# One keys-and-values-only tile, another instruction order and bank map in the second block, and one operation per rotary sine product

**Profile.** How to read it: one execution, slowest core, us unless ns; L and a number is a source line. 1 busy time by engine, 2 the same in 40 slices (tenths; PEclk the granted TensorE clock), 3 DMA queues, 4 the chain that set the end, 5 groups by cost and what they waited for, 6 DMA issues and landing times. The chain is left out here.

```text
span 2072.7 us, 88356 instructions; the slowest of 8 cores (2061.8 to 2072.7 us)
## 1 busy us (share of the span) xinstructions
PE 1969.4 (95%) x32727; PEld 1687.9 (81%) x32727; DVE 1771.3 (85%) x4304; ACT 1674.3 (81%) x3218; POOL 1735.5 (84%) x2196
## 2 busy tenths in 40 slices
PE   5999999999999999999999999999999789897887
PEld 3788888888888888888888888888886567776776
DVE  4999899998999999999999999999973679777884
ACT  3798888898889989889988988898984368776774
POOL 5899888998889989899889998899970489877873
PEclk8999999999999999999999999999998999999998
DMA  6111212112121121211212112211210021121110
GB/s 170 38 43 48 74 41 61 51 41 74 47 63 43 42 81 38 64 51 42 74 47 63 43 42 81 59 43 51 69 42 23 1 61 40 54 83 60 48 50 25
DMA packets 70220, 112.52 MB, mean 54 GB/s; under 512 B 10043, under 2 KB 39619, under 8 KB 68390
## 3 DMA queue, kind: packets, MB, share of 16 engines
q1 hardware_dynamic: 69798, 106.87, 18.1%
HBM read 46.93 MB, written 0.13 MB: 23 GB/s over the span
## 5 line engine op out<-in xcount | busy, mean ns | idle before, releaser
L1252 POOL TENSOR_TENSOR qk<-raw,scratch 128x512 f32<-128x512 f32 x468 | 599.6, 1282 | 55.1 <-PE bank L349 39.1
L1291 POOL TENSOR_TENSOR qk<-qk,inv 128x512 f32<-128x512 f32 x468 | 479.3, 1046 | 0.2 <-POOL inv L1279 0.2
L638 ACT ACTIVATE scratch<-bank 128x512 f32<-128x512 f32 x468 | 268.0, 595 | 164.5 <-PE bank L339 144.9
L337 PE MATMUL bank<-w_hi,x_hi 128*128 128x512 f32 x702 | 333.2, 475 | 18.9 <-issue 7.6
L938 DVE TENSOR_TENSOR scratch<-bank,tab 128x256 f32<-128x256 f32 x936 | 345.7, 411 | 3.6 <-POOL tab L1238 1.0
L947 DVE TENSOR_REDUCE sums<-scratch 128x8 f32<-128x512 f32 x468 | 317.3, 680 | 12.4 <-ACT scratch L638 8.9
L928 DVE TENSOR_TENSOR raw<-bank,tab 128x512 f32<-128x512 f32 x468 | 318.5, 683 | 0.4 <-ACT scratch L638 0.3
L1297 POOL TENSOR_TENSOR scratch<-scratch,rinv 128x512 f32<-128x512 f32 x234 | 243.1, 1043 | 74.2 <-DVE rinv L970 45.7
L627 ACT ACT_TABLE_LOAD x230 | 295.1, 1283 | 6.6 <-issue 2.5
L349 PE MATMUL bank<-identf,qk 128*128 128x128 f32 x1872 | 285.6, 278 | 14.1 <-POOL qk L1291 6.8
L696 ACT ACTIVATE pT<-bank 64x512 f32<-64x512 f32 x468 | 276.4, 591 | 9.2 <-PE bank L349 3.9
(11 more groups left out here) (157 smaller groups left out, 3676.6 us busy)
## 6 DMA issues: line engine op xcount, KB each, us to landing
v_area<-v_area SPq DMA_DIRECT2D x234, 192.0 KB, 3.2
wraw<-w_qkv_dram SPq DMA_DIRECT2D x11, 1536.0 KB, 8.0
v_area<-v_area SPq DMA_DIRECT2D x105, 128.0 KB, 2.3
trig_sb<-trig_dram SPq DMA_DIRECT2D x96, 128.0 KB, 3.1
wo<-w_o_dram SPq DMA_DIRECT2D x12, 512.0 KB, 4.6
w<-w_dram SPq DMA_DIRECT2D x12, 341.0 KB
w<-w_dram SPq DMA_DIRECT2D x12, 128.0 KB
xm<-x_t_dram SPq DMA_DIRECT2D x4, 256.0 KB, 7.5
```

Source lines behind the costliest of these rows:

```text
L337: nc.tensor.matmul(out[:, :], hi, w_part(w_hi, a.L, k), start=True, stop=False)
L1252: nc.gpsimd.tensor_tensor(qk[:, i, :], cosp[:, i, :], sinp[:, i, :], ALU.add).then_inc(rope_done[i], 1)
L1291: nc.gpsimd.tensor_tensor(heads(qk[:, i, :]), heads(qk[:, i, :]), per_head(rnorm[:, i, :]), ALU.mult).then_inc(norm_done[i], 1)
```

**Starting point.**

| | us |
|---|---|
| median of 3 runs | 2075.59 |
| lowest and highest | 2075.14, 2077.22 |
| the profiled execution, its time | 2074.47 |
| its span on the slowest core (core 0) | 2072.7 |
| spans of the 8 cores | 2061.8 to 2072.7 |
| busy on core 0: TensorE (PE) | 1969.4 (95%) |
| VectorE (DVE) | 1771.3 (85%) |
| ScalarE (ACT) | 1674.3 (81%) |
| GpSimd (POOL) | 1735.5 (84%) |

**Computes.**

```python
def attn_layer(x, Wqkv, qs, ksc, Wo):
    q, k, v = split_heads(x @ Wqkv)                  # 3 x 1024 columns
    q = l2norm(q) * qs
    k = l2norm(k) * ksc
    q = q * cos * scale + rotate_half(q) * sin * scale      # rotate_half: (x1, x2) -> (-x2, x1)
    k = k * cos / scale + rotate_half(k) * sin / scale
    return local_attention(q, k, v) @ Wo             # keys of the own window and of the one before
...
for i in range(6):
    x = attn_layer(shift_tokens(x), ...) + x
    x = ffn_layer(shift_tokens(x), ...) + x          # layer norm, 128 -> 682, a * gelu(gate), 341 -> 128
...
x = x + 0.5 * block(layernorm(x))
x = x + full_attention(layernorm(x))
x = x + 0.5 * block(layernorm(x))
```

**Change tried.** Three things.

- The first of the four tiles in the third layer of the second block only makes keys and values: its query projections, query transposes, scores, softmax, values product, output projection, layer norm and FFN are left out, since no later layer reads that tile. The loops number such a tile apart (`count`, `m`), and the operations after attention now go by a `Unit`, which here is one tile (`UNIT = 1`), so their shapes stay as they were.
- In the second block, each engine's list (`layer_step`) has another order, and the bank map of its four tiles is another one. In the first block, the six weight chunks of the next layer are rounded and split three tiles later in the layer than before.
- In both blocks, each rotary sine product, before two VectorE operations of 128x256 (one for each half of a head), is one of 128x512 that reads the two halves in swapped order.

```diff
-        CHUNKS_AT = {1 + k: (k,) for k in range(W_CHUNKS)}
+        CHUNKS_AT = {4 + k: (k,) for k in range(W_CHUNKS)}
...
-                 [Banks(qk=[0, 5, 7, 6], v=[6, 4], q=[7, 2], k=[0, 0], s=[4, 5], p=[1, 2], o=[2, 0], y=6, mean=0, var=0, spread=2, gate=2, up=2, down=4),
...
+                 [Banks(qk=[0, 1, 5, 5], v=[0, 7], q=[0, 0], k=[2, 2], s=[1, 5], p=[2, 4], o=[5, 3], y=1, mean=5, var=4, spread=2, gate=3, up=6, down=4),
...
+        KEYS_ONLY = {(DEPTH + DEPTH // 2 - 1, TILES - QT)}
...
+        FOR_KEYS = ("round_x", "rest_of_x", "tables", "floor_sums", "refine", "log_sums", "first_guess",
+                    "transpose_k", "place_k", "halo", "project_v", "place_v", "carry_v", "next_trig")
+
+        def needed(tile, op, *part):
+            if not tile.keys_only or op.__name__ in FOR_KEYS:
+                return True
+            by_chunk = ("project_qk", "squares", "cosine", "sine", "sum_squares", "rotate", "normalise_qk")
+            return op.__name__ in by_chunk and part[0] >= HALVES
...
         def run(tile, op, *part):
-            if tile is not None:
+            if tile is not None and needed(tile, op, *part):
                 op(tile, *part)
...
             def layer_step(s, at):
-                run(at[3][2], p_times_v)
-                run(at[3][3], project_v, 0)
-                run(at[3][1], ffn_down)
-                run(at[3][2], project_out)
-                run(at[3][3], project_v, 1)
-                run(at[2][1], project_qk, 0)
...
+                run(at[8][2], ffn_gate)
+                run(at[8][2], ffn_up)
+                run(at[8][3], p_times_v)
+                run(at[7][0], transpose_k, 0)
+                run(at[7][0], transpose_q, 1)
+                run(at[7][0], project_v, 1)
...
             def squares(a, i):
                 done(act, qk_done[i], a)
-                if i >= 2:
+                if i >= 2 and not a.keys_only:
                     done(act, ssq_done[i - 2], a)
+                elif i >= 2:
+                    before(act, ssq_done[i], a)
                 else:
...
-                tb = tab[:, i // 2 * 2 + 1, :]
-                half = DH // 2
-                for o in range(2):
-                    last = nc.vector.tensor_tensor(
-                        heads(sinp[:, i, :])[:, :, o * half:(o + 1) * half],
-                        heads(banks[a.bank.qk[i]][:, :])[:, :, (1 - o) * half:(2 - o) * half],
-                        over_heads(tb[:, o * half:(o + 1) * half], half), ALU.mult)
-                last.then_inc(sin_done[i], 1)
+                halves = heads(banks[a.bank.qk[i]][:, :]).rearrange("p h (o d) -> p h o d", o=2)
+                table = tab[:, i // 2 * 2 + 1, :].rearrange("p (o d) -> p o d", o=2).unsqueeze(1)
+                nc.vector.tensor_tensor(heads(sinp[:, i, :]).rearrange("p h (o d) -> p h o d", o=2), halves[:, :, ::-1, :],
+                                        table.broadcast_to([P, HEADS_PER_HALF, 2, DH // 2]), ALU.mult)\
+                    .then_inc(sin_done[i], 1)
```

More of the change, by code:

```diff
@@ L273, in schedule @@
                         j = (t - layers[0][0]) % len(BANKS[blk])
-                        now[t] = At(blk * DEPTH + l, n, tiles, t, before.get(t) if l else None, BANKS[blk][j],
-                                    X_LAST_USE[blk][j])
+                        L = blk * DEPTH + l
+                        if (L, t) in KEYS_ONLY:
+                            unit = None
+                        else:
+                            with_unit = [i for i in tiles if (L, i) not in KEYS_ONLY]
+                            unit = Unit(L, u, with_unit, t, UNIT, BANKS[blk][j])
+                            u += 1
+                        now[t] = At(L, n, m, tiles, t, before.get(t) if l else None, BANKS[blk][j],
+                                    X_LAST_USE[blk][j], unit)
+                        m += unit is not None
                         n += 1
@@ L278, in schedule @@
                     before = now
+            turns = [(L, j) for L in range(DEPTH) for j in range(TILES // UNIT)]
             entries = [a for now in of_layer[:DEPTH] for a in now.values()]
-            turns = [(L, j) for L in range(DEPTH) for j in range(TILES)]
             ends = [None] * (STAGES - 1)
@@ L290, in bass_macaron @@
         STEPS, TURNS, TILE_STEPS = schedule()
+        LAST_UNIT = [max(a.unit.n for a in TILE_STEPS if a.L // DEPTH == blk and a.unit) for blk in range(2)]
         LAST_N = [max(a.n for a in TILE_STEPS if a.L // DEPTH == blk) for blk in range(2)]
-        LAST_OF = {a.L: a.n for a in TILE_STEPS if a.last}
+        LAST_OF = {a.L: a for a in TILE_STEPS if a.last}
         def w_part(ring, L, k):
@@ L309, in run, with count, after @@
         def run(tile, op, *part):
-            if tile is not None:
+            if tile is not None and needed(tile, op, *part):
                 op(tile, *part)
+        def count(s, tile):
+            return tile.m if any(s is q for q in BY_QUERY) else tile.n
+        def after(s, tile):
+            return s, count(s, tile) + 2
         def done(eng, s, tile):
-            eng.wait_ge(s, tile.n + 2)
+            eng.wait_ge(s, count(s, tile) + 2)
         def before(eng, s, tile):
-            eng.wait_ge(s, tile.n + 1)
+            eng.wait_ge(s, count(s, tile) + 1)
         bank_read = {b: () for b in range(len(banks))}
@@ new lines, in layer_step @@
+                run(at[8][3], mean)
+                run(at[7][2], project_qk, 1)
+                run(at[8][3], variance)
+                run(at[7][2], project_qk, 2)
+                run(at[7][1], transpose_k, 0)
+                run(at[7][1], transpose_q, 0)
+                run(at[8][3], spread)
+                run(at[7][2], project_qk, 3)
+                run(at[8][3], ffn_gate)
+                run(at[7][1], transpose_q, 1)
+                run(at[8][3], ffn_up)
+                run(at[7][1], transpose_k, 1)
@@ new lines, in layer_step @@
+                run(at[7][1], scores, 0)
+                run(at[7][0], transpose_p, 1)
+                run(at[7][0], transpose_p, 0)
+                run(at[8][3], ffn_down)
+                run(at[7][1], project_v, 0)
+                run(at[7][1], scores, 1)
+                run(at[7][0], p_times_v)
+                run(at[7][3], project_qk, 0)
+                run(at[7][3], project_qk, 1)
+                run(at[7][0], project_out)
+                run(at[7][1], project_v, 1)
+                run(at[7][3], project_qk, 3)
@@ new lines, in layer_step @@
+                run(at[7][3], project_qk, 2)
+                run(at[7][2], transpose_k, 1)
+                run(at[7][0], mean)
+                run(at[7][2], transpose_q, 0)
+                run(at[7][2], transpose_k, 0)
+                run(at[7][0], variance)
+                run(at[7][2], transpose_q, 1)
+                run(at[7][1], transpose_p, 1)
+                run(at[7][2], scores, 0)
+                run(at[7][0], spread)
+                run(at[7][1], transpose_p, 0)
+                run(at[7][0], ffn_up)
@@ L838, in layer_step @@
[L838 to L848 removed]
+                run(at[7][1], log_sums)
@@ new lines, in layer_step @@
+                run(at[7][1], first_guess)
+                run(at[7][0], place_q, 0)
+                run(at[7][0], halo)
+                run(at[8][2], gelu)
+                run(at[7][0], place_k, 0)
+                run(at[7][0], place_q, 1)
+                run(at[8][3], place_o)
+                run(at[7][0], place_k, 1)
+                run(at[7][0], place_v, 0)
+                run(at[7][0], place_v, 1)
+                run(at[7][0], exponentials, 0)
+                run(at[7][2], squares, 0)
@@ new lines, in layer_step @@
+                run(at[8][3], ln_squares)
+                run(at[7][1], halo)
+                run(at[7][2], squares, 1)
+                run(at[7][0], exponentials, 1)
+                run(at[7][2], squares, 2)
+                run(at[7][1], place_k, 0)
+                run(at[7][1], place_q, 0)
+                run(at[7][2], squares, 3)
+                run(at[8][3], gelu)
+                run(at[7][2], log_sums)
+                run(at[7][1], place_q, 1)
+                run(at[7][2], first_guess)
@@ new lines, in layer_step @@
+                run(at[7][1], place_k, 1)
+                run(at[7][0], place_p, 1)
+                run(at[7][0], place_p, 0)
+                run(at[7][0], place_o)
+                run(at[7][3], squares, 0)
+                run(at[7][3], squares, 1)
+                run(at[7][2], halo)
+                run(at[7][1], place_v, 0)
+                run(at[7][1], exponentials, 1)
+                run(at[7][1], exponentials, 0)
+                run(at[7][1], place_v, 1)
+                run(at[7][3], squares, 3)
@@ new lines, in layer_step @@
+                run(at[7][3], squares, 2)
+                run(at[7][2], place_k, 1)
+                run(at[7][0], ln_squares)
+                run(at[7][2], place_q, 0)
+                run(at[7][2], place_k, 0)
```

(210 more changed lines are left out.)

666 lines of the change are left out of this document (217 added, 449 removed).

**Outcome.** Run time went down by 0.53%.

The changed kernel takes 0.9947 of the time before, 95% interval 0.9934 to 0.9961: about 11 us less. The medians of five executions each are 2067.68 us and 2075.89 us.

What follows compares the result with a forecast made beforehand. TensorE was taken to bound the first block, chains through all engines and their order the second. Tile 8, sine 3 and order 4 us sum to 15 us off, to about 2061 us, range 2046 to 2075.

Steps and rivals of the forecast that it cites:

- The first block would not move: First block: TensorE, busy 300.00 of 300 us, sets the time; shorter sine product and later weight chunks count 0 us.
- The keys-only tile: Second block: about 10 us of TensorE and 6.7 us of GpSimd work go; 8 us off the end.
- The sine product: Second block: 0.15 us saved each, 0.6 us a tile, 12 us of VectorE over 20 tiles; perhaps 3 us reach the end.
- the swapped read: First block, a less likely rival: the swapped read costs over 1.1 us and fills VectorE; slower in all 0.12.
- The new order and banks: Second block: TensorE idles 10 to 15%; better filling allowed 4 us, the least certain term.
- The strongest other side: Second block's order: one badly placed take-over of about 4 us in six layers costs 24 us, giving 2088; slower in all 0.12.

**Why the prediction was right in time, and where its sum was not.**

(A mean span is the mean of one core's span, over cores and executions; the ratios are of the kernels' times, those of the slowest core.) The main cause of the measured 11 us is that three things end the second block earlier: the keys-only tile (5.4 us when it alone was added to the kernel before, and 6.7 us without the two waits for a DMA that are told below), the new order (4.2 us, mean spans of 2061.9 and 2057.7 us without and with it) and the one-operation sine (1.4 to 2.3 us by mean spans, up to 6 us by ratios). In the order tile, sine, order the mean spans step from 2068.7 to 2063.3, 2061.9 and 2057.7 us. Forecast were 15 us, from 8, 4 and 3.

**The first block would not move: right.** TensorE is busy 300.00 of 300 us there before and after. VectorE's relief of 4.7 us in 300 and the later weight chunks moved the block's end by 0.6 us, from 1575.40 to 1574.80 us on the slowest core.

**The keys-only tile, forecast 8 us of about 10 us of TensorE work: about the right size, partly hidden.** With the FFN weights loaded early in both kernels, the tile in full and the tile with keys and values only differ by 6.7 us in mean span and by 9 us in the ratio. TensorE's busy time falls there by 11.2 us and its idle time grows by 4.2 us. Added to the kernel before, the tile gives 5.4 us. TensorE's busy time falls by 10.9 us there, but its idle time grows by 7.1 us, half of it (3.6 us, from 14.2 to 17.8 us in the mean over the cores) in the wait for the value moves. In the changed kernel the load of the FFN weights costs another 2 to 3 us: that load alone, issued at the head of SyncE's list, takes the ratio from 0.9947 to 0.9933 (intervals overlapping) and the mean span from 2057.7 to 2055.6 us. That this hides a part of the tile's gain is an argument; the full tile was not run with the load late.

**The sine product, forecast 0.15 us a chunk, 0.6 us a tile and 3 us at the end: the term was mis-sized by a factor of two.** The forecast took the mean duration of one half, 415 ns, twice. But consecutive VectorE operations overlap in the rows: 151 halves kept the engine busy 56.0 us, 0.37 us each. Two of them cost 0.74 us and the whole one 0.67 us, 0.07 us a chunk and 0.3 us a tile. The first block shows about the same, 4.7 us for some 19 tiles. What reached the end, 1 to 6 us, can't be told from the 3 us forecast. But the path that was to carry it shows little of it: the forecast took the 11.8 us for which GpSimd stood idle for the two rotary products (4.6 us of them ended by a sine product, 7.2 by a cosine product), and in the old order with the tile the new sine took only 0.5 us off that idle time (12.8 to 12.3 us on core 0). By which way the sine's 1 to 6 us reach the end stays open. That the swapped read is no dearer than the plain one was right: 681 ns beside the cosine's 682.

**The new order and banks, forecast 4 us from better filling of TensorE: the number was right by luck and the reason wrong.** The net 4.2 us is a gain and a loss. In the old order SyncE issues the 1.5 MB load of the query, key and value weights of the layer after next 0.43 us before two value moves of 192 KB; the moves land 9.0 us after their issue where the median takes 2.7 us, and TensorE is idle 14.2 us for them over the second block (mean over the cores), 17.8 us once the tile is shortened and 20.2 us with the new sine as well. With the tile and the sine in the old order, and nothing changed but the load put behind the two moves, the kernel took 0.9877 of the time before, against 0.9967 without: 17 to 19 us from one line of one list. The new order has the load behind those moves too and no such wait in its trace. Against that same kernel (old order, load behind the moves) it is 13 us slower in mean span (2044.8 to 2057.7 us). That the loss lies in the other lists and the banks, and in the FFN load, follows from what differs between the two (the first block's later weight chunks differ as well); which of them makes it was not tried one by one, but the FFN load is 2 to 3 us of it. In the two profiled executions, 16.9 us apart in the mean over the cores, the addition of the first FFN biases of each layer shows where the kernel with the old order gets ahead: 6.3 us by the first layer's mark, 1.0 us more to the second and 1.5 us more to the fourth, 1.9 and 2.2 us in the next two, and 3.9 us behind the last. At the start TensorE waits 4.0 us once for a VectorE product, a wait that the kernel with the old order hasn't among its larger ones. From 1640 us on, TensorE is busy 8.8 us longer in the new order, for the same matmuls at a mean granted clock of 0.94 against 0.96, and idle 8.1 us longer. So better filling is not what it gave. GpSimd is the engine that it filled better (idle for the two rotary products 3.1 us on core 0 against 12.0 us), and GpSimd's idle time was not what held the kernel: the faster one has more of it.

**The strongest other side, a badly placed operation in an in-order list, at 2088 us:** it didn't come as a whole, but its mechanism was there twice. It was in the kernel before, as the load in front of the moves, and in smaller form in the changed one, as the FFN load behind them. The prediction looked at the order of the compute engines and not at SyncE's, whose list the diff changed as well; the waits of TensorE for a DMA, 11.8 us over three waits on the slowest core, stood in the trace before and would have pointed at it.

**What to carry to other kernels.**

Read who ends TensorE's waits before you price an order of instructions: a wait on a small transfer, released long after the transfer's usual time, points at what the same engine issued just before it. Put large loads that are needed late behind small transfers that are needed at once. And price a merged VectorE operation by busy time over count, not by the mean duration of one, when operations of that engine run back to back.

**What the runs showed of the hardware.**

- A move of 192 KB within SBUF lands 2.7 us after its issue in the median and 9.0 us after it when it is issued 0.43 us behind a load of 1.5 MB (itself 7.5 us) by the same engine (kernel before, core 5; the slowest move of a core takes 7.9 to 10.9 us). With the load behind the two moves the slowest of these moves on core 5 takes 4.0 us.
- VectorE reads PSUM with the two halves of each head swapped, as one operation of 128x512, in 681 ns, and in plain order in 682 ns.
- After 7.02 us of idle TensorE (kernel before, core 5) the 64 matmuls of a values product took 3.69 us instead of 2.08 us, and the granted clock in 1899 to 1904 us was 0.50 of full speed (1.2 of 2.4 GHz), where it had been 1.00 in 1889 to 1893 us. The idle time ahead of a product doesn't settle it alone: on the same core one product took 3.64 us after 2.89 us of idle time, and another 2.08 us after 2.73 us.
- Two operations of VectorE that follow each other overlap in the trace: 151 products of 128x256 out of PSUM last 415 ns each in the mean, but keep the engine busy only 56.0 us, 371 ns each.
